# Graph attention with an MLP: the next unit's h ahead of the softmax numerators and of z on ScalarE, and z's blocks last on VectorE

### Which function is being tuned?

```python
x = node_features                                # 64 graphs x 128 nodes x 256
for l in range(3):
    si, sj = x @ attn_w[l, :d], x @ attn_w[l, d:]
    scores = leaky(si[:, :, None] + sj[:, None, :] + attn_b[l], 0.2)
    attn = softmax(where(mask, scores, -inf))
    h = layernorm(x + attn @ x, g1[l], beta1[l])
    ff = gelu(h @ W1[l] + b1[l]) @ W2[l] + b2[l]  # 256 -> 1024 -> 256
    x = layernorm(h + ff, g2[l], beta2[l])
y = layernorm(x_input + x)
```

### What was edited?

Only the order of two queues in a step changes. On ScalarE the high part of the next h comes first, then the numerators, then z two units ahead (before: z, numerators, h). On VectorE the low part of h comes ahead of the dots, and the blocks of z come behind the low part of x and the inverse sums (before, the blocks came ahead of the dots and the low part of h behind them). SyncE's and GpSimd's queues stay.

```diff
@@ ScalarE, step @@
+                if ahead:
+                    h_high(t + 1)
+                if scores:
+                    softmax_numerators(t + 3)
                 if mix:
                     normalise1(t + 2)
-                if scores:
-                    softmax_numerators(t + 3)
-                if ahead:
-                    h_high(t + 1)
                 if close and update:
                     normalise2(t - 1)
@@ VectorE, step @@
                 if scores:
                     masked_scores(t + 3, kept)
                     leaky_minimum(t + 3)
-                if mix:
-                    z_blocks(t + 2)
+                if ahead:
+                    h_low(t + 1)
                 if dots:
                     own_dots(t + 4, late=piece[2] if piece is not None and piece[:2] == (1, 1) else 4)
                 if dots:
                     source_dots(t + 4)
                     own_scores(t + 4)
-                if scores and not out:
+                if scores:
                     x_low(t + 3)
                     invert_sums(t + 3)
-                if ahead:
-                    h_low(t + 1)
-                if scores and out:
-                    x_low(t + 3)
-                    invert_sums(t + 3)
+                if mix:
+                    z_blocks(t + 2)
                 if scores:
                     pt_low(t + 3)
```

### What does the profiler show before the change?

The page is one execution under the profiler, slowest core; times in us unless marked ns, Lnnn a source line. Parts: engine busy times, 40 slices in busy tenths (PEclk is TensorE's granted clock), DMA queues, the critical chain, the costliest instruction groups (busy, mean ns, idle before and its releaser), DMA issues.

```text
span 1221.7 us, 27394 instructions
## 1 busy us (share of the span) xinstructions
PE 1184.9 (97%) x7697; PEld 1077.9 (88%) x7697; DVE 1056.9 (87%) x2989; ACT 1073.7 (88%) x1917; POOL 797.9 (65%) x646
## 2 busy tenths in 40 slices
PE   2999999999999999999999999999999999999997
PEld 2788999999999988999999999998999888888996
DVE  7998898888888888888888888888899999999747
ACT  4889999999999989999999999998999988998863
POOL 3787777766654346545654554354588887888896
PEclk9999999999999999999999999999999999999999
DMA  6664522332221444222322221243332433333421
GB/s 211 199 209 130 179 98 89 95 111 78 78 70 53 139 129 144 92 86 88 90 83 87 70 70 53 70 149 117 100 105 86 121 99 108 104 106 107 134 87 52
DMA packets 120464, 130.72 MB, mean 107 GB/s; under 512 B 13992, under 2 KB 98636, under 8 KB 120396
## 3 DMA queue, kind: packets, MB, share of 16 engines
q1 hardware_dynamic: 118652, 127.55, 32.9%
q10 hardware_dynamic: 1744, 2.36, 0.6%
HBM read 83.51 MB, written 46.37 MB: 106 GB/s over the span
## 4 chain that ended last, share of the span: by engine, by line
PE 72%; DMA 7%; DVE 6%; issue 5%; POOL 5%; SPq 2%; ACT 2%; POOLq 0%; DVEq 0%; ACTq 0%
PE ps_hid L1528 22%; PE ps_mlp L1581 11%; PE ps_mlp L1576 11%; PE ps_mlp L1577 11%; PE ps_hid L1532 11%; PE ps_mix L1460 4%; DMA blocked<-masks 4%; DMA sj_parts<-sj_blocks 3%; POOL w_raw L680 2%; SPq L450 1%; PE ps_scores L1482 1%; DVE dot_junk L986 1%; DVE neg_scores L1047 1%; POOL scratch L638 1%; DVE stats L1104 1%
## 5 line engine op out<-in xcount | busy, mean ns | idle before, releaser
L1576 PE MATMUL ps_mlp<-w_hi,act_hi 128*128 128x256 f32 x1528 | 378.2, 285 | 0.5 <-ACT act_hi L888 0.5
L1577 PE MATMUL ps_mlp<-w_lo,act_hi 128*128 128x256 f32 x1528 | 374.7, 283 | 0.0
L1171 DVE TENSOR_TENSOR act_lo<-ps_hid,act_hi 128x512 fp32r<-128x512 f32 x384 | 261.7, 682 | 107.6 <-ACT act_hi L888 106.5
L885 ACT ACTIVATE ps_hid<-ps_hid,cols 128x512 f32<-128x512 f32 x384 | 253.8, 661 | 53.5 <-PE ps_hid L1532 37.5
L1576 PEld LDWEIGHTS ps_mlp<-w_hi,act_hi 128*128 128x128 f32 x1528 | 292.6, 191 | 2.6 <-ACT act_hi L888 0.7
L1577 PEld LDWEIGHTS ps_mlp<-w_lo,act_hi 128*128 128x128 f32 x1528 | 293.0, 192 | 1.9
L351 POOL TENSOR_TENSOR X<-X,g_rows 128x1024 f32 (+1 forms) x46 | 113.6, 2470 | 216.6 <-ACT X L831 216.6
L1528 PE MATMUL ps_hid<-ht_hi,w_hi 128*128 128x512 f32 x764 | 239.9, 395 | 4.0 <-DVE act_lo L1171 3.9
L888 ACT ACTIVATE act_hi<-ps_hid 128x512 fp32r<-128x512 f32 x384 | 229.9, 599 | 12.1
L1532 PE MATMUL ps_hid<-ht_lo,w_hi 128*128 128x512 f32 x764 | 236.4, 390 | 0.9 <-DVE ht_lo L1163 0.9
L1528 PE MATMUL ps_hid<-ht_hi,w_lo 128*128 128x512 f32 x764 | 236.2, 390 | 0.0
(11 more groups left out here) (114 smaller groups left out, 1910.2 us busy)
## 6 DMA issues: line engine op xcount, KB each, us to landing
zt_raw<-z_parts SPq DMA_DIRECT2D x188, 128.0 KB, 2.8
z_parts<-res SPq DMA_DIRECT2D x46, 512.0 KB, 2.6
sj_rows<-sj_parts SPq DMA_DIRECT2D x46, 256.0 KB, 5.3
blocked<-masks SPq DMA_DIRECT2D x32, 256.0 KB, 5.6
w_raw<-in_x_dram SPq DMA_DIRECT2D x16, 512.0 KB, 6.0
out_dram<-w_raw SPq DMA_DIRECT2D x15, 512.0 KB, 3.2
w_raw<-in_L_gnn_W_dram SPq DMA_DIRECT2D x4, 1024.0 KB, 8.4
X<-in_x_dram SPq DMA_DIRECT2D x4, 1024.0 KB, 7.3
```

The lines of the kernel that those rows point to most:

```text
L885: act.activation(ps_hid[c % 3][:, :], ps_hid[c % 3][:, :], ACT.Gelu, bias=col(b1_cols, u, c)).then_inc(gelu_done, 1)
L1171: dve.tensor_tensor(act_lo[:, c, :], ps_hid[c % 3][:, :], act_hi[:, c, :].bitcast(F32), ALU.subtract).then_inc(act_lo_done, 1)
L1576: pe.matmul(dst, act_hi[:, c, tok], w2_hi[:, c, :], start=(c == 0), stop=False)
L1577: pe.matmul(dst, act_hi[:, c, tok], w2_lo[:, c, :], start=False, stop=False)
```

### How fast was the old version?

| what | us |
|---|---|
| time, median of 3 (lowest, highest) | 1223.59 (1222.84, 1223.98) |
| the profiled execution's own time | 1223.68 |
| its span in the trace | 1221.7 |
| PE, PEld busy in the span | 1184.9, 1077.9 |
| DVE, ACT, POOL busy in the span | 1056.9, 1073.7, 797.9 |
| low part of h (L1163), blocks of z (L1141), low part of x (L1074), one of each | 1.2, 1.2, 1.2 |
| ScalarE's one-column table operation at a step's end, at 920.31 and at 1145.52 | 9 steps apart, 25.0 each |
| the same at 602.83, 627.14 and 651.46 | 24.3 a step |
| store of z, issue to landing, median | 2.6 |
| mask load, issue to landing, median | 5.6 |
| SyncE's issues in one late step: output store, zt loads, sj store, sj rows, mask | at 1021.62, 1022.30, 1024.67, 1027.50, 1028.21 |

### What happened to the run time?

The edit cost 1.1% of the run time.

| | before | changed |
|---|---|---|
| median (lowest to highest), us | 1223.78 (1222.84 to 1224.01) | 1237.03 (1235.38 to 1239.3) |
| ratio to before, 95% interval | | 1.0114 (1.0101 to 1.0126) |
| profiled execution's own time, its span in the trace | 1223.68, 1221.7 | 1235.38, 1233.6 |
| PE busy, DVE busy | 1184.9, 1056.9 | 1188.4, 1088.1 |
| a step of layer 3 with output, mean of nine | 25.02 | 25.98 |

The change costs 13.3 us by the medians, 1.1%, and 11.7 us between the two profiled executions. VectorE does the same instructions and is busy 31 us more; the low part of h alone (L1163) is busy 90.4 us for 56.6.

What follows compares the result with a forecast made beforehand. TensorE bounds most of the kernel, the mask's loop layer 3's steps with output. Ten steps give +10 us, two layer boundaries 1, TensorE's queue absorbs 1 or 2: about +9.5, so 1233 us, range 1224 to 1242.

Steps and rivals of the forecast that it cites:

- TensorE sets the time in the middle: Most of the kernel: near 610 us TensorE is busy in all of a 24.4 us stretch, so neither new order can win.
- ScalarE's wait for GpSimd's deviations in layer 3 goes: Layer 3's steps with output: putting h and numerators first removes ScalarE's wait ahead of z, 13.1 us over 11 times.
- A loop through masked scores, output store, zt loads, sj and mask load: Layer 3's steps with output, 25.0 us: the loop held to be the limit; zt loads delay the mask in SyncE's in-order queue.
- The zt loads come 0.8 to 1.9 us later in a step: Layer 3's steps with output: zt loads wait for the later z store; say 1.0 us a step, ten steps +10 us.
- The low part of h takes the transpose's place: VectorE beside GpSimd's shift, layer 3's steps with output: low h may itself lose up to 2 us.
- The sum of 13.3 us up to the zt loads: Late step, masked scores to zt loads: scores through z store and issue, 13.3 us for 12.5 before, +0.8 us a step.
- Two layer boundaries: At two layer boundaries the mask is late already, adding 1 us; TensorE's queue absorbs 1 or 2 us at first.
- The other side, 1217.5 us,: Layer 3's steps with output: ScalarE's late end drives 25.0 us, so 0.7 us excess goes in nine steps; faster 0.15.

### Why was the prediction right, and where its sizes were off?

**Main cause.** The new order puts VectorE's low part of h beside GpSimd's shift of the residual in layer 3, which adds a constant row to 128x1024 numbers. Both read two tensors from SBUF, and the later one waits the other out: the low part of h takes 3.22 us for 1.2. Before, the 32x32 block transpose of z stood in that place, ran beside the shift at its own 1.24 us, and left only 0.85 us of the shift for the first dot to wait. The low part of h came 5 us later, clear of the shift. These are the two in the kernel before; the shift ran from 1036.82 to 1039.23 us:

```profile
1037.08 1.24 DVE L1141 STREAM_TRANSPOSE res<-z 128x1024 f32<-128x1024 f32 x1
...
1042.35 1.21 DVE L1163 TENSOR_TENSOR ht_lo<-zt_raw,ht_hi 128x1024 fp32r<-128x1024 f32 x1
```

With nearly all of the shift left out in both orders the change costs 1.4 us (1217.67 to 1219.04); with it, 13.3 us (1223.78 to 1237.03). The longer low part of h acts in two ways: it makes VectorE's work of a step longer, and it delays z's blocks behind it and so the loads of zt and of the mask.

The Trainium skill, "SBUF — State Buffer", section "Who interferes with whom", says that a VectorE instruction with two SBUF inputs contends with a GpSimd instruction that reads SBUF, and that whichever comes second blocks until the first is done. The trace agrees: in a late step of the changed kernel (layer 3, with output) the shift starts at 1019.24 and ends at 1021.64, the low part of h starts at 1019.50, and 3.22 us is the 2.14 us left of the shift and about 1.1 of its own. The same section says that an instruction with at most one SBUF input, outside the two-port modes, does not contend; the transpose at 1.24 us agrees.

**TensorE sets the time in the middle, and nothing is won there.** Right. At 821 us the two kernels are 0.2 us apart. (The 24.3 us a step that the prediction takes from the windows stand in the table of times before.)

**ScalarE's wait for GpSimd's deviations in layer 3 goes, and that brings nothing.** Right. 13.1 us of wait vanished, and the time rose; ScalarE waited 14.0 us for the mix and 12.4 us for the row maxima in its place.

**A loop through masked scores, output store, zt loads, sj and mask load limits the late step, a step of layer 3 that also writes output.** Half right. With the late mask loads left out, the changed kernel gains 6.8 us and the kernel before 3.7, so the mask did hold up the step. But 10.2 of the 13.3 us of difference stay without it. The prediction took the loop as the one limit. VectorE's own work of a step stands close behind it: without the late masks the changed order still takes 25.07 us a step for 24.61. That is 0.46 of the 0.96 us that a late step loses, so the masks carry about half of the loss in the late steps and none of the 3.4 us lost before them.

**The zt loads come 0.8 to 1.9 us later in a step, say 1.0, and ten steps give 10.** The step's size came out: 25.98 for 25.02 us, 0.96 a step, 8.6 us over nine steps. That it came out at 1.0 is in part luck. In the late step looked at, the zt loads came 1.75 us later against the masked scores (14.26 for 12.51), near the upper edge; sj and the mask then came faster, 0.36 us up to the mask's issue and 0.40 from there to the next masked scores, which leaves 0.99. The prediction had no term for these 0.76 us.

**The low part of h takes the transpose's place and may lose up to 2 us itself.** Right in size, 2.0 us, but treated as the upper edge of a range. It was the rule, in every late step, and it was the chief term. The sum of 13.3 us up to the zt loads had the first dot held up by 0.85 us in its stead; that dot took 0.41 us, its own time.

**Two layer boundaries add 1 us for the mask, and TensorE's queue absorbs 1 or 2 at first.** Wrong, and this is the step that failed: nothing was absorbed, and 3.4 us were lost by 924 us, ahead of the nine late steps. At the start of layer 2 no time is lost (505.00 against 505.60 us). At the start of layer 3 a second meeting stands where the time is lost. VectorE and GpSimd of the changed kernel there:

```profile
863.31 2.40 POOL L719 TENSOR_TENSOR X<-X,c_rows 128x1024 f32<-128x1024 f32 x1 [3.46 <-DVE neg_scores L1058]
...
863.87 2.93 DVE L1163 TENSOR_TENSOR ht_lo<-zt_raw,ht_hi 128x1024 fp32r<-128x1024 f32 x1
...
869.66 2.39 POOL L351 TENSOR_TENSOR X<-X,g_rows 128x1024 f32<-128x1024 f32 x1 [3.95 <-ACT X L831]
...
869.73 2.35 DVE L1022 TENSOR_SCALAR neg_si<-si_raw,bias_attn 128x4 f32<-128x4 f32 x1
```

The first delay pushes VectorE's later work into GpSimd's next operation. A subtraction on 128x4 numbers, 0.19 us alone, takes 2.35. TensorE waits 1.7 us for the low half of the probabilities, and the next step is 27.0 us long (898.34 less 871.38) for 24.3. With nearly all of the shift left out, the same subtraction took 0.19 us and the two orders were 0.3 us apart there (step ends at 920.90 and 920.57 us). With the late masks left out and the shift whole, the loss there stayed, 4.0 us.

**The other side, 1217.5 us,** needed ScalarE's late end to drive the late step. ScalarE was freed of the wait and the step grew, so in the changed kernel it did not. For the kernel before no run settles it: with the late masks left out, ScalarE still waited 8.5 us for the deviations and the step was 24.61 us.

In sum the prediction had 9.5 us and the medians gave 13.3, within its range. Its direction and the place of the loss, the late steps of layer 3, were right; the part that it gave the mask's loop was too large, and the meeting of the low part of h with the shift, in the late steps and at the start of the layer, was too small in it.

### What carries over to other kernels?

When two engines hold each other up at SBUF, as VectorE and GpSimd did here, the order on one of them is also a schedule against the other. Before moving an instruction, look at what the other engine runs at that moment. Keep operations that ran at their own length there in the shadow of the other's long ones, as the transpose of z was in the kernel before. One tensor input is no warrant by itself: the subtraction on 128x4 numbers has one, and was held up. A delay of about 2 us can bring on the next meeting. An experiment that takes a wait away by reordering a queue may only make a new wait; leaving out the transfer or the operation in both orders told more.

### What did the runs show of the hardware that was not expected?

- A small operation is not spared: one on 128x4 numbers took 2.35 us for 0.19, so it waited 2.2 us, and one on 128x1024 took 3.22 us for 1.2, so it waited 2.0.
- Such meetings can come in a row. With z's blocks put between the low part of h and the dots in the changed kernel, four meetings in a step of layer 2 came with steps of 35.6 us for 24.3, and the kernel took 1609 us. The granted clock of TensorE in the stretch from 700 to 730 us was then 0.83, and TensorE stood idle there for 8.8 us.
- A store of 512 KB issued behind two loads of 256 KB on the same queue landed after 5.8 us (median) for 2.6. Moving the spreading of sj and the mask load ahead of it cost the kernel before 18 us.
